# Experts' second bias: written into PSUM by ScalarE instead of added by one-row products

## The diff under test

The bias table is loaded onto all 128 partitions instead of one. Before an expert's down products, ScalarE copies the bias into the bank that they will use; all products then add to what the bank holds, and the one-row product with start=True is gone. Two products with zeros open the banks once, at the start of the stage. The biases of the next couple's first two experts are written right after the copies of this couple's last two.

```diff
-                b2 = sb("f_b2", [1, EXPERTS, D], F32, sc)
+                b2 = sb("f_b2", [P, EXPERTS, D], F32, sc)
...
-                        e.dma_start(b2[:, :, :], a["L0_ffn_b2"].unsqueeze(0)).then_inc(b_in, 16)
+                        e.dma_start(b2[:, :, :], a["L0_ffn_b2"].unsqueeze(0).to_broadcast([P, EXPERTS, D])).then_inc(b_in, 16)
...
                         hist.begin(e)
+                        for x in range(2):
+                            t = nc.tensor.matmul(psY[x][:, :, :].rearrange("p m (h c) -> p (m h) c", h=2), hist.zb[:, :], hist.zb[:, :].unsqueeze(1).to_broadcast([P, 4, P]),
+                                                 start=True, stop=True)
+                        t.then_inc(cleared, 1)
...
                                 e.wait_ge(hidden, q * UP + FC * (x + 1))
 
-                                if q or x >= 2:
-                                    e.wait_ge(copied, q * DOWN + x - 1)
+                                e.wait_ge(biased, q * DOWN + x + 1)
                                 for j in range(m):
-                                    nc.tensor.matmul(psY[x % 2][:, j, :], ones[0:1, :], b2[0:1, x, :], start=True, stop=False)
                                     for f in range(FC):
                                         t = nc.tensor.matmul(psY[x % 2][:, j, :], hid[x % 2][:, f, j * P:(j + 1) * P], w2[:, x, f, :],
-                                                             start=False, stop=(f == FC - 1))
+                                                             start=False, stop=True, skip_group_check=True)
                                 t.then_inc(down, 1)
...
+                        def set_bias(q, x):
+                            if q or x >= 2:
+                                e.wait_ge(copied, q * DOWN + x - 1)
+                            else:
+                                e.wait_ge(cleared, 1)
+                            m = sizes(q)[2]
+                            nc.scalar.activation(psY[x % 2][:, 0:m, :], b2[:, x:x + 1, :].to_broadcast([P, m, D]), ACT.Copy).then_inc(biased, 1)
+
+                        set_bias(0, 0)
+                        set_bias(0, 1)
...
                             for x in range(2, EXPERTS):
                                 copy_out(x - 2)
+                                set_bias(q, x)
                                 gelus(x)
-                            copy_out(EXPERTS - 2)
-                            copy_out(EXPERTS - 1)
+                            for x in range(EXPERTS - 2, EXPERTS):
+                                copy_out(x)
+                                if q + 1 < COUPLES:
+                                    set_bias(q + 1, x + 2 - EXPERTS)
                             e.wait_ge(copied, (q + 1) * DOWN)
```

More of the change, by code:

```diff
@@ L1257, in gat_stage @@
                 psY = [sc.enter_context(nc.psum_tensor(f"f_psY{j}", [P, 2, D], F32)) for j in range(2)]
-                w_in, b_in, turned, xT_ready, up, hidden, down, copied, y_kept = (
-                    sem(f"f_{n}") for n in ("w_in", "b_in", "turned", "xT_ready", "up", "hidden", "down", "copied", "y_kept"))
+                w_in, b_in, turned, xT_ready, up, hidden, biased, cleared, down, copied, y_kept = (
+                    sem(f"f_{n}") for n in ("w_in", "b_in", "turned", "xT_ready", "up", "hidden", "biased", "cleared", "down", "copied", "y_kept"))
                 tile_in = [sem(f"f_tile_in{k}") for k in range(2)]
```

## What the kernel has to compute

```python
for ei in range(NUM_EXPERTS):                          # 4
    g = jnp.where(topk_i == ei, w, 0.0).sum(-1)
    hh = gelu(x @ W1[ei] + b1[ei], approximate=False)  # [6250, 512]
    out = out + g[..., None] * (hh @ W2[ei] + b2[ei])  # [6250, 256]
```

## Where the time went without the edit

| | |
|---|---|
| time, median of 3 runs | 4431.38 us (4431.14 to 4434.73) |
| profiled execution, its own time | 4431.77 us |
| its span | 4430.1 us |
| PE busy | 3890.8 us (88%) |
| DVE busy | 2430.5 us (55%) |
| ScalarE (ACT) busy | 773.0 us (17%) |
| GpSimd (POOL) busy | 3145.4 us (71%) |
| gathers of edge records, L1503 | 896, mean 1034 ns, first at 2942.9, last at 4212.1 us |
| down products, L1597 | 1568, mean 393 ns, first at 2979.5, last at 4176.4 us |
| between 3100 and 3200 us | PE 82.61, DVE 60.26, ACT 20.17, POOL 77.45 us busy of 100 |

### One profiled run, no edit

The page is one execution under the profiler, slowest core; times in us unless marked ns, Lnnn a source line. Parts: engine busy times, 40 slices in busy tenths (PEclk is TensorE's granted clock), DMA queues, the critical chain, the costliest instruction groups (busy, mean ns, idle before and its releaser), DMA issues. The chain is left out here.

```text
span 4430.1 us, 65579 instructions
## 1 busy us (share of the span) xinstructions
PE 3890.8 (88%) x18755; PEld 3213.9 (73%) x18755; DVE 2430.5 (55%) x5810; ACT 773.0 (17%) x1369; POOL 3145.4 (71%) x3148
## 2 busy tenths in 40 slices
PE   3889999999999799999999999938888999999620
PEld 2678888888888678888888888826666788888510
DVE  6854555555455456555665566535653166545358
ACT  0122222111100022222111100002212222222200
POOL 2477777777777477777777777737777777777740
PEclk8999999999999899999999999969999999999855
DMA  6356665555555466666555555451111122212265
GB/s 216 102 188 215 212 203 198 192 188 184 177 167 159 130 204 210 211 212 199 189 189 192 172 181 166 143 123 32 32 32 42 32 61 77 51 42 59 51 236 191
DMA packets 282223, 648.88 MB, mean 146 GB/s; under 512 B 77507, under 2 KB 171492, under 8 KB 256653
## 3 DMA queue, kind: packets, MB, share of 16 engines
q0 software_dynamic: 126928, 270.11, 22.3%
q1 hardware_dynamic: 121761, 231.67, 15.6%
q10 hardware_dynamic: 33196, 142.92, 8.3%
HBM read 466.14 MB, written 186.31 MB: 147 GB/s over the span
## 5 line engine op out<-in xcount | busy, mean ns | idle before, releaser
L926 POOL DMA_INDIRECT e_got<-h_d,src_t x1960 | 1981.6, 1011 | 599.5 <-issue 430.3
L1017 PE MATMUL e_psA<-e_by_node,e_got 128*128 128x256 f32 x7840 | 1771.0, 382 | 62.5 <-SPq L1114 57.2
L1017 PEld LDWEIGHTS e_psA<-e_by_node,e_got 128*128 128x128 f32 x7840 | 1476.8, 191 | 271.2 <-issue 79.5
L1503 POOL DMA_INDIRECT rec<-gat_table,srt x896 | 926.9, 1034 | 305.5 <-issue 272.8
L876 DVE SCALAR_TENSOR_TENSOR e_by_node<-iota_row,rel_t,coef 128x256 f32<-128x256 f32 x1960 | 899.1, 482 | 347.4 <-PE e_psA L1017 333.8
L986 PE MATMUL e_psX<-basis,e_sums 128*128 128x256 f32 x3136 | 698.0, 381 | 16.2 <-DMA e_sums<-sums_d 16.2
L986 PEld LDWEIGHTS e_psX<-basis,e_sums 128*128 128x128 f32 x3136 | 599.2, 191 | 141.3 <-issue 46.1
L1053 ACT ACTIVATE e_stage<-e_psA 128x512 f32<-128x512 f32 x392 | 234.0, 597 | 2239.5 <-PE e_psA L1017 2239.5
L814 DVE TENSOR_TENSOR e_rooted_rows<-e_psX,e_bias 128x256 f32<-128x256 f32 x98 | 41.6, 425 | 800.6 <-PE e_psX L986 800.6
L1582 PE MATMUL f_psU<-f_xT,f_w 128*128 128x256 f32 (+1 forms) x1600 | 390.1, 387 | 28.2 <-ACT f_xT L1650 26.0
L1597 PE MATMUL f_psY<-f_w,f_hid 128*128 128x256 f32 x1568 | 392.4, 393 | 0.0
(11 more groups left out here) (379 smaller groups left out, 2761.6 us busy)
## 6 DMA issues: line engine op xcount, KB each, us to landing
sums_d<-e_stage ACTq DMA_DIRECT2D x98, 1024.0 KB
e_sums<-sums_d SPq DMA_DIRECT2D x98, 1024.0 KB
e_got<-h_d,src_t POOLq DMA_INDIRECT x1960, 2.9
y_d<-f_y ACTq DMA_DIRECT2D x24, 1024.0 KB
o_y<-y_d SPq DMA_DIRECT2D x45, 512.0 KB, 6.5
rec<-gat_table,srt POOLq DMA_INDIRECT x896
e_own<-h_d SPq DMA_DIRECT2D x98, 128.0 KB
run_d<-rec SPq DMA_DIRECT2D x16, 768.0 KB
```

Of the source, the lines that this page charges most:

```text
L926: e.indirect_dma_start(out=got[:, j, :], out_offset=None, in_=h_d[l][:, :], in_offset=bass.IndirectOffsetOnAxis(ap=src_t[:, s:s + 1], axis ...
L1017: m = nc.tensor.matmul(psA[:, bass.ds(places[s % 4] + c * (CELL // 2), CELL // 2)], got[:, j, c * P:(c + 1) * P], by_node[s % MADE][:, :, ...
L1503: e.indirect_dma_start(out=rec[:, n, 0:REC], out_offset=None, in_=gat_table[:, :], in_offset=bass.IndirectOffsetOnAxis(ap=srt[:, n, 0:1], ...
```

## Measured

About level: a run takes 0.26% less time than it did.

| | before | after |
|---|---|---|
| time, median of 11 runs | 4433.73 us (4426.34 to 4436.88) | 4421.88 us (4418.11 to 4427.60) |
| span of the profiled execution | 4430.1 us | 4417.2 us |

The ratio is 0.9974 (95% interval 0.9965 to 0.9983): 11.5 us faster, with 7.5 to 15.5 us in the interval.

What follows compares the result with a forecast made beforehand. The prediction took GpSimd's chain of indirect transfers to bound the expert stage, not PE. From 4431.4 us it took off the 7.0 us wait and added about 0.5 us for masks beside gathers: 4424.9 us, range 4420.0 to 4430.0.

Steps and rivals of the forecast that it cites:

- the case that had most of the chances, within 0.2%: Whole kernel: time stays within 0.2% of the time before, chance 0.77; faster by more than that had 0.19.
- the 7.0 us that GpSimd waits: Before the first scatter of node rows: GpSimd's wait for DVE's placed signal goes, 7.0 us off the time.
- the rest of PE's saving shortens nothing: Expert stage: some 60 us of PE over 25 couples becomes slack, since the same transfers must still be issued.
- The size of PE's saving: One-row products in the expert stage: 0.85 us per expert, 3.4 us per couple, 27 us over the first eight couples.
- The histogram's last product: PE's first eight couples: the histogram ends about 27 - 5 - 3 = 19 us sooner, above the 7.0 us needed.
- ScalarE's write before the turned tile's copy: Each couple's start, where PE waits for that copy: about 0.6 us per couple goes back, 5 us over eight.
- The wide load of the biases and the products that open the banks: Wider bias load and two clearing products: may cost 3 us once, taken off the histogram's earlier end.
- the gathers' own time: Gathers in the expert stage: a few DVE masks now run beside them, adding about 0.5 us.

## Afterwards

### Why the prediction held, and where its steps missed

The forecast was 4424.9 us with a range of 4420.0 to 4430.0, and the median came out at 4421.88. The time lies in the range, but the gain was put at 6.5 us and was 11.5 us (7.5 to 15.5), and the case that had most of the chances, within 0.2%, is not the one that came: 0.26% faster. Some luck is in the hit: the forecast counted from 4431.38 us, the median of three runs, while the median of eleven was 4433.73. With 11.5 us off the lower figure the time would have been 4419.9, just below the range.

**The main cause of the gain: GpSimd no longer waits for the signal that positions are placed.** The forecast said that GpSimd's chain of gathers and scatters bounds the expert stage, and that PE's saving can shorten it at one place only, the 7.0 us that GpSimd waits, before its first scatter, for a signal of DVE that follows the histogram. After the change that wait is gone. In the kernel before, moving this wait eight gathers later, with PE's work untouched, gave 8.4 us by itself (4 to 12 us in the interval) of the change's 11.5. The change in the first eight couples alone, those that carry the histogram, gave 9.8 us (5.8 to 13.7); the change in the other 17 alone gave nothing that shows (ratio 0.9999, 0.9991 to 1.0008), with a wait of 8.2 us in its profile.

**That the rest of PE's saving shortens nothing.** This held. The one-row products were 136 us of busy time, and PE's last down product came 78 us earlier (4098.3 instead of 4176.4), yet from the last gather to the end it took 218 us as before (217.1 to 218.0 in all eight profiles). The saving shows as DVE's wait for gathered records, 39.5 us before and 204.8 us after. PE's granted clock fell with its work: between 4000 and 4100 us, at the end of the expert stage, PE was busy for 68 us at a mean granted clock of 0.85 after, and for 98 us at 1.00 before. It cost the time nothing that shows: the 218 us from the last gather on stayed.

**The size of PE's saving: half of what it was.** The forecast took a block of one one-row product and the four full ones behind it, 2.55 us, for an expert, with 0.85 us of one-row products per expert, and so 3.4 us per couple. A block is one tile of an expert, and each product stands as two records: 392 records for 196 products. The removed product is 0.8 us per expert and tile, 6.4 us per couple, and in the histogram's steady part a couple, from its first mask to the next couple's, fell from 51.2 to 44.9 us, that is by 6.3 us. The histogram's last product came 50.2 us earlier (3373.7 to 3323.5), against 19 us forecast. It did no harm to the sum, since more than 7.0 us was enough either way; at a longer wait it would have decided.

**ScalarE's write before the turned tile's copy: forecast as 0.6 us back per couple, measured as none.** From PE's transposes at a couple's start to its first product up it took 1.95 us before (3115.80 to 3117.75) and 1.99 after (3143.71 to 3145.70). ScalarE had been idle for 0.50 us in between, after its last copy, and the write runs in that gap. A kernel without bias, without the writes and without the wide load, took 44.9 us per couple like the change, and 4420.22 us, 10.2 us faster than before, as much as the change within the intervals.

**The wide load of the biases and the products that open the banks, 3 us once.** PE's first product up came 20.1 to 20.3 us after the first gather in the three profiles with the narrow load, and 21.9 to 24.0 us after it in the five with the wide one: 2 to 4 us, so the size was about right. It only moved the histogram, which ended 50 us sooner even so.

**What the forecast had with the wrong sign: the gathers' own time.** It added 0.5 us for masks of DVE beside gathers; in the profiles the gathers took less, 921.7 us instead of 926.9, and 923.9 in a second profile of the change, so 3 to 5 us less. A gather takes 0.94 us alone and longer beside some instructions of DVE, and 3.7 us of the saving lies in the first 320 gathers, where DVE makes its masks: with the old pace of couples (51.2 us) those gathers were lengthened by 29.6 to 32.5 us in sum in four profiles, with the new (44.9 us) by 26.0 to 28.4 us in four. The two groups don't overlap, yet they lie only 1.2 us apart, and over all 896 gathers they do overlap (79.4 to 83.2 and 76.4 to 80.4 us). So that PE's pace changes how masks and gathers meet is likely and not shown beyond doubt, and the hold of a gather by DVE was seen in the traces only. It would fit the gap between 8.4 us for the wait alone and 11.5 us for the change; the medians of these two kernels on one chip were 5.3 us apart, but their intervals overlap (4.4 to 12.0 and 7.1 to 16.4 us), so that share of the timed gain isn't settled.

### What to carry to other kernels

Find the engine whose own chain spans the stage, and look for its few waits on the others: those, and not the busiest engine's time, are what work taken from the others can win. A wait on a signal that comes a few microseconds late can often be won by moving the wait behind work that doesn't need it, which here gave 8.4 of 11.5 us for one constant. Count how many records a product makes before a row's mean is used as its cost. And profile the same kernel twice before a few microseconds between two profiles are explained: here 2 of the 5 us by which the gathers differed did not come back.

### What was not expected of the hardware

- A one-row product with 256 columns cost PE about 0.8 us per tile, about as much as two of the four full products of 128 rows beside it (16 of their records take 3.5 us, so one product of two records takes 0.44 us).
- A gather issued by GpSimd takes 0.94 us, 1.24 us when it meets a mask of DVE, 1.97 us beside a multiply of 1.22 us and 4.28 us when it falls badly in a burst of scans of 5.82 us; but at most 0.96 us when it begins during an instruction of 1.22 us that reads one operand from PSUM, in all 451 cases. With the same gathers and the same masks, the sum of these lengthenings over the first 320 gathers differed between kernels of the old and of the new pace of PE by 1.2 to 6.5 us.
- The first gather of the stage began anywhere between 2935.3 and 2944.0 us in eight profiles, although the program ahead of it is the same in all, and at 2942.3 and 2935.3 us in the two profiles of the change: up to 9 us of the difference between two profiles lies ahead of the gathers.
